# A broadcast load of the experts' biases in four parts, each behind one turned tile of slots

### Which function is being tuned?

```python
router_logits = jnp.einsum('bsh,he->bse', x, router_w) + router_b
router_probs = jax.nn.softmax(router_logits, axis=-1)
top_k_probs, top_k_indices = jax.lax.top_k(router_probs, K)
...
expert_out = jax.nn.gelu(jnp.einsum('bsh,ehd->ebsd', x, expert_w) + expert_b[:, None, None, :])
combined = jnp.einsum('bse,ebsd->bsd', gates, expert_out)
return jnp.einsum('bsd,df->bsf', combined, out_w) + out_b
```

### Which lines change?

The one load of `eb` becomes four loads of two experts' biases each (512 KB in SBUF). Before the n-th of them SyncE waits until 3, 4, 5 or 6 tiles of slots are turned. The stores behind them in SyncE's program stay behind them. VectorE waits for all four.

```diff
+    BIASES_AT_ONCE = 2
...
             sp.wait_ge(s["dve_bias_rows"], 1)
-            sp.dma_start(eb[:, :, :].rearrange("p e d -> p (e d)"),
-                         expert_b.rearrange("e d -> (e d)").rearrange("(a n) -> a n", a=1).broadcast_to([P, NE * D])
-                         ).then_inc(s["loaded_biases"], 16)
+            for e in range(0, NE, BIASES_AT_ONCE):
+                sp.wait_ge(s["pe_slot_turned"], 3 + e // BIASES_AT_ONCE)
+                some = expert_b[e:e + BIASES_AT_ONCE, :].rearrange("e d -> (e d)").rearrange("(a n) -> a n", a=1)
+                sp.dma_start(eb[:, e:e + BIASES_AT_ONCE, :].rearrange("p e d -> p (e d)"),
+                             some.broadcast_to([P, BIASES_AT_ONCE * D])).then_inc(s["loaded_biases"], 16)
             for m in (last - 1, last):
                 for st in range(HALVES):
                     keep_xn(m, st)
...
-            dve.wait_ge(s["loaded_biases"], 16 * 2 * DH // NE + 16)
+            dve.wait_ge(s["loaded_biases"], 16 * 2 * DH // NE + 16 * NE // BIASES_AT_ONCE)
```

### Where does the old version spend its time?

The page is one execution under the profiler, slowest core; times in us unless marked ns, Lnnn a source line. Parts: engine busy times, 40 slices in busy tenths (PEclk is TensorE's granted clock), DMA queues, the critical chain, the costliest instruction groups (busy, mean ns, idle before and its releaser), DMA issues.

```text
span 748.0 us, 16610 instructions
## 1 busy us (share of the span) xinstructions
PE 675.2 (90%) x5699; PEld 539.0 (72%) x5700; DVE 526.9 (70%) x1240; ACT 417.1 (56%) x1077; POOL 158.0 (21%) x310
## 2 busy tenths in 40 slices
PE   4788988879999999999999999796769989998998
PEld 3577877768777787877778787564557778886886
DVE  7999883657777787787878777867842744446775
ACT  5864644577767676676667667755433423334111
POOL 5200000110120201212111120111822232236660
PEclk9889999989999999999999999999889999999999
DMA  7501255300000010000001002426543356666895
GB/s 204 193 1 29 114 143 143 72 1 2 3 29 28 14 42 0 28 28 28 28 14 42 0 28 86 169 71 218 187 172 120 120 151 208 202 188 207 262 331 173
DMA packets 54684, 76.29 MB, mean 102 GB/s; under 512 B 24729, under 2 KB 27033, under 8 KB 54514
## 3 DMA queue, kind: packets, MB, share of 16 engines
q1 hardware_dynamic: 40978, 42.56, 17.8%
q0 software_dynamic: 5920, 19.40, 9.4%
q10 hardware_dynamic: 7744, 13.77, 5.0%
HBM read 45.55 MB, written 30.16 MB: 101 GB/s over the span
## 4 chain that ended last, share of the span: by engine, by line
PE 68%; DVE 16%; ACT 5%; issue 4%; DMA 3%; POOL 2%; ACTq 0%; DVEq 0%; POOLq 0%; SPq 0%
PE ps L2313 41%; PE ps L2419 8%; PE ps L2429 4%; PE ps L2412 4%; PE ps L2492 3%; DVE ring L1578 3%; DVE ring L1577 3%; ACT prb L1135 2%; PE ps L2260 1%; DMA rows_in<-xn_dram,token_of 1%; PE ps L2436 1%; PE ps L2291 1%; DVE prb L1657 1%; PE ps L2304 1%; PE ps L2379 1%
## 5 line engine op out<-in xcount | busy, mean ns | idle before, releaser
L1135 ACT ACTIVATE prb<-ps,negmax 128x257 f32<-128x257 f32 x256 | 117.7, 479 | 4.7 <-DVE negmax L1648 3.7
L1648 DVE TENSOR_REDUCE negmax<-ps 128x2 f32<-128x514 f32 x128 | 82.4, 685 | 13.5 <-PE ps L2412 13.5
L2419 PE MATMUL ps<-ident,prb 128*128 128x128 f32 x512 | 83.4, 286 | 9.4 <-DVE prb L1657 3.4
L2419 PEld LDWEIGHTS ps<-ident,prb 128*128 128x128 f32 x512 | 57.0, 143 | 33.9 <-issue 10.7
L1657 DVE TENSOR_SCALAR prb<-prb,rrec 128x258 f32<-128x258 f32 x256 | 73.5, 351 | 2.3
L2313 PE MATMUL ps<-ew_hi,xnT_hi 128*128 x160 | 68.5, 428 | 3.9 <-DVE xnT_lo L1999 3.4
L1356 ACT ACTIVATE rows_out<-ps 128x512 f32<-128x512 f32 x40 | 23.9, 598 | 79.0 <-DVE ps L2068 60.2
L2313 PE MATMUL ps<-ew_lo,xnT_hi 128*128 x160 | 64.7, 404 | 0.0
L2313 PE MATMUL ps<-ew_hi,xnT_lo 128*128 x160 | 64.3, 402 | 0.0
L917 POOL DMA_INDIRECT rows_in<-xn_dram,token_of x40 | 40.7, 1018 | 107.9 <-PE ps L2492 88.9
L1999 DVE TENSOR_TENSOR xnT_lo<-ps,xnT_hi 128x512 fp32r<-128x512 f32 x34 | 23.5, 690 | 55.9 <-ACT xnT_hi L1335 55.7
(11 more groups left out here) (480 smaller groups left out, 1812.3 us busy)
## 6 DMA issues: line engine op xcount, KB each, us to landing
y_slots<-rows_out ACTq DMA_DIRECT2D x40, 256.0 KB, 3.4
ew<-in_L_ffn_expert_w_dram SPq DMA_DIRECT2D x8, 1024.0 KB, 5.5
h_dram<-h_ob SPq DMA_DIRECT2D x17, 256.0 KB, 2.0
xn_dram<-tok SPq DMA_DIRECT2D x17, 256.0 KB, 2.2
h_late<-h_dram SPq DMA_DIRECT2D x12, 256.0 KB, 4.5
out_dram<-h_late SPq DMA_DIRECT2D x11, 256.0 KB
y_slots<-u_sb SPq DMA_DIRECT2D x9, 256.0 KB, 5.7
tok_dram<-so SPq DMA_DIRECT2D x4, 512.0 KB, 3.2
```

The costliest lines, as they stand in the source:

```text
L1135: e = act.activation(prb[:, u % 2, j, 0:KEYS], ps[:, j, 0:KEYS], ACT.Exp, bias=negmax[:, u % 2, j:j + 1], accum_out=rowsum[:, u % 2, j:j + 1])
L1648: dve.tensor_reduce(negmax[:, u % 2, 2 * b:2 * b + 2], ps[:, 2 * b:2 * b + 2, 0:KEYS], AX_X, ALU.max, negate=True).then_inc(s["dve_max"], 1)
L2419: mm = pe.transpose(ps[:, 4, (2 * j + tt) * P:(2 * j + tt + 1) * P], prb[:, u % 2, 2 * b + j, tt * P:(tt + 1) * P], ident[:, :])
```

### What were the times without the change?

| | us |
|---|---|
| time, median of 3 runs | 752.23 (751.95 to 752.47) |
| time of the profiled execution | 749.79 |
| its span | 748.0 |
| TensorE matmul busy | 675.2 (90%) |
| VectorE busy | 526.9 (70%) |
| ScalarE busy | 417.1 (56%) |
| GpSimd busy | 158.0 (21%) |

### What was expected?

The prediction took TensorE to be bound by the fifth tile's gather, slowed by bias and store traffic. Gains of about 2.4 us there and 1 us of clock, 3.4 us together, gave 748.7 us, range 746.8 to 751.2.

### What happened to the run time?

Slower: a run takes 0.9% more time than it did.

The kernel became slower: 759.15 us (median of 4 runs, 757.82 to 759.22) against 752.35 us before (4 runs, 751.95 to 752.62). The ratio is 1.009, with a 95% interval of 1.0075 to 1.0105. The prediction was 748.7 us.

What follows compares the result with a forecast made beforehand.

Steps and rivals of the forecast that it cites:

- sum of gains: Fifth tile's gather about 2.4 us plus the clock behind it 1 us: 3.4 us, up to 4.7.
- best case: Upper end of the summed gains at the fifth tile: up to 4.7 us.
- What the gather gains: Fifth tile's gather, freed of the bias traffic, falls from 6.20 to 3.5–4.2 us: 2.7 us at best, 2.4 likely.
- its own work: Fifth tile's gather: the 6.20 us are GpSimd's descriptor work under VectorE's load, part of the 753.0 us rival; no separate chance.
- What the clock gives back: Matmuls behind the fifth tile's gather: half the idle time gives back about half of 2 us: 1 us.
- Nothing later should take it back: After the fifth tile's gather: late biases, stores, gathers and SyncE's waits stay off the path, so no loss.
- the bunched traffic: Late parts and stores behind the sixth tile push the eighth tile's gather past its slack: 753.0 us; no separate chance.

### Why was the prediction wrong?

The forecast was 748.7 us, from a sum of gains of 3.4 us; the kernel took 759.15 us, a loss of 6.8 (ratio 1.009, 1.0075 to 1.0105). The forecast's own arithmetic is a little loose: 752.23 less 3.4 is 748.8, and less its best case of 4.7 is 747.5, where its range begins at 746.8. Neither matters beside the miss. **The main cause of the loss is a store that the diff does not touch: the class rows' store of `h` (256 KB out of the buffer `h_ob`) stands behind the load of the biases in SyncE's program and was held with it until six tiles of slots were turned (transposed by TensorE). ScalarE waits for it before it overwrites its source buffer, and stood still for 8.79 us; TensorE idled 7.65 us behind it.** With the four parts kept and that one store put ahead of the third part, the kernel took 749.79 us; with the kernel before and that one store alone held back, 755.2 us against 752.29.

**What the gather gains: right.** The prediction said that the 2 MB load, issued at once, slowed GpSimd's gather of the fifth tile, and that it would fall from 6.20 us to between 3.5 and 4.2. It took 3.56 us. With the load moved whole behind the stores and until the fifth tile was turned, the kernel took 748.21 us: the load is the traffic, and the four 256 KB stores at their old place do not hold the gather. GpSimd's instruction for the gather took 1.12 us with and without the load, so it was not its own work that grew. The Trainium skill, DMA: Bandwidth & Descriptors, section "Issuing engines are not separate DMA queues", says that transfers started by SyncE, ScalarE or GpSimd all run on the same 16 DMA engines and interleave. This case agrees: GpSimd's gather was slowed by SyncE's load, 6.20 against 3.56 us.

**What the clock gives back: about right in sum, but not where it was looked for.** The prediction took 1 us, half of the loss behind an idle time half as long, all of it from the expert matmuls behind the gather. From its first matmul to its bias the fourth tile's expert took 5.68 us before (2.79 + 0.43 + 2.02 + 0.44) and 5.28 us after (2.52 + 0.43 + 1.89 + 0.44): 0.4 us. The fifth tile's turn, 1.12 us before and 0.66 after, gave 0.46 us that had not been counted. Together that is 0.86 us, but 0.33 us of idle time between the turn and the first expert matmul is new, so with the gather's 2.64 us the gain up to the end of this expert is 3.17 us. With the store put ahead, the stretch from the fifth tile's gather to the seventeenth's is 2.85 us shorter than before, and the time is 2.5 us below before's (749.79 against 752.29; 1.5 to 3.8 by the interval). The forecast gain of 3.4 lies within that.

**"Nothing later should take it back": the step that failed.** The prediction looked up who needs the biases (VectorE, near 573 us) and who needs the late `xn_dram` stores (the gathers from about 600 us), and called the waits and issues on SyncE off the path. It left out the class rows' store of `h`, which stands behind the load and waits with it. Its data in HBM is read back only after 635 us, but its completion also frees the buffer `h_ob`, and ScalarE waits for that near 557 us. Before the change the store was in at about 547.6 us, 10 us ahead of need, so the wait appeared in no list of waits. The forecast put this term at nothing; it cost 10.65 us, as added up below.

**How the loss adds up.** From the end of the fourth tile's expert to the first router matmul (553.58 to 570.66 us after, 554.59 to 562.02 before) the stretch grew from 7.43 to 17.08 us: 9.65 us. Of it 7.65 is TensorE's idle time and 2.0 the low clock behind it (the rest of the fifth tile's expert took 0.80 + 2.56 + 0.72 us against 0.24 + 1.40 + 0.42). The router's matmuls behind it, 1.21 us before and 2.21 after, add 1.0. That is 10.65 us of loss; ahead of it, from the gather to the end of the expert, 3.17 us were gained (13.06 us before, 9.89 after). The difference, 7.48 us, is what the traces show from the fifth tile's gather to the seventeenth's: 59.94 us before, 67.43 after.

**Why the one store cost 9.4 us here and 2.9 when it alone was late.** The 9.4 us are 759.15 less 749.79, the changed kernel with the store late and with it ahead; the loss of 6.8 is less because the gather's gain is taken off. In the changed kernel it stood behind the last part of the biases and four stores of 256 KB, whose issue took 1.97 us, so it was issued 2.4 us after that last part; with these on their way the DMA engines moved 383 GB/s, and it landed in 5.63 us. Alone it was issued at once and landed in 1.99 us. TensorE's idle time was 7.65 against 1.62 us, and the granted clock behind it was 0.50 against 1.00. So the bunched traffic that the prediction named as its strongest rival did act, but not on the eighth tile's gather: it made the late store later. With that traffic kept and the store ahead of it, the kernel was 2.5 us faster than before. The Trainium skill, DMA: Bandwidth & Descriptors, section "Queues, rings and completion order", says that each DMA engine takes a queue's descriptors in ring order. The same store's 5.63 us behind 1.5 MB of its own queue (the last part of the biases and the four stores) and 1.99 us without them agree with this, though the traces do not tell that order from mere sharing of the engines.

What is not told apart: the kernel with the load whole behind the stores and the one with four parts and the store ahead differ by 1.6 us in their medians (748.21 and 749.79). Eight of the ten runs of the one lie below all ten of the other, so the difference is likely real, though the intervals of their ratios to before overlap (0.9935 to 0.9966 and 0.9949 to 0.998). Between the two gathers their traces differ by only 0.28 us (56.81 and 57.09), and no run says where the rest comes from; what the bunched traffic costs in the kernel with the store ahead is one candidate, and it is not shown.

### What carries over to other kernels?

A wait added to an engine that only issues transfers holds every transfer behind it in its program. List all of them, and for each the completion's every waiter, the one that reads the data and the one that reuses the source buffer; search the program for the semaphore, as this wait, with 10 us of slack, showed in no view of the trace. Then move only the large transfer behind the small ones that others wait for: here that took 748.21 us, and the added waits in front of the small ones 759.15 us, against 752.29 and 752.35 us before.

### What did the runs show of the hardware that was not expected?

TensorE's clock did not fall in proportion to its idle time. Behind 1.62 us of idle (the kernel before with the class rows' store alone held back) the clock of the 5 us window stayed at 1.00 and the next six matmuls took 1.38 us; behind 7.65 us (after the change) it was 0.50 and six took 2.56 us. At the fifth tile, 5.44 us of idle before the change and 2.83 us after it differ less: the first six matmuls took 2.79 and 2.52 us, the whole expert 5.68 and 5.28 us. With 3.13 us of idle (store put ahead) it took 5.05 us, and with 3.22 us (load moved whole) 5.12 us; the fifth tile's expert before, at the full clock, took 1.57 + 0.24 + 1.40 + 0.42 = 3.63 us. So an idle time about half as long gave back 0.4 to 0.6 of some 2.05 us on these matmuls. The clock ahead of the idle time differed between the traces too (0.87 in the window from 535 to 540 us before, 0.66 after), and no run holds it fixed.

One and the same store, the class rows' 256 KB, landed in 1.99 us alone, in 5.63 us behind 1.5 MB of its own queue, and in 6.5 us behind the 2 MB load and 1 MB of stores.
